# The first stage of an attention-times-mixture kernel, rearranged by groups of four token tiles

## The edit

The first stage goes by groups of four token tiles (512 tokens). Loads of x and of the weights alternate in pieces of four tiles, and the weights lie whole in a space that is free at that time. Each tile of x is normalised in place, split into its two f16 parts before it is turned (rounded part by ScalarE, remainder by GpSimd), and the two parts are turned as eight f16 transposes into one PSUM bank, which one VectorE copy takes out; the same parts go to the DRAM table, through four buffers instead of two. Projection tiles go token group by token group; TensorE begins them when four weight tiles and four x tiles are turned, and the other turns stand one by one between projection tiles, in two banks of their own. The router's logits come after 16 projection tiles. The four large writes of zeros to DRAM are issued between the stores of later projection tiles. The value tiles' evictions alternate with the row maxima of the first two heads, and on TensorE the scores of these heads stand between value tiles. VectorE's second half of the splits of the last eight weight tiles stands among the routing steps.

```diff
...
+        at = 2 * S
+        qk_f, qk_p, x16 = [], [[], []], []
         for i in range(4):
-            v, at = carve(at, [P, D]); wst.append(v)
-        for i in range(2):
-            v, at = carve(at, [P, D]); xn.append(v)
+            v, at = carve(at, [P, 2, D], F16); x16.append(v)
...
+        w_raw = v_flat[:, 0:(RQ + RO) * D].rearrange("p (r d) -> p r d", d=D)
...
+        def w_pos(r):
+            return r if r < 4 else 4 + r if r < 8 else 17 + r
+
+        def x_pos(t):
+            return 4 + t if t < 4 else 9 + t
+        R_POS, NTURN, TB = 12, RQ + RO + 1 + NT, 2
+        VAL_DONE = 9 + NT + 6
...
+            load_x(0)
+            load_w(0)
+            load_x(1)
+            sp.dma_start(slope[:, :], slopes.partition_broadcast(P)).then_inc(const_ld[3], 16)
             sp.dma_start(qk_bias[:, :], qkv_b[0:2 * D].rearrange("(r p) -> p r", p=P),
                          allow_slow_non_contiguous=True).then_inc(const_ld[0], 16)
+            load_w(1)
+            sp.dma_start(rwst[:, :], router_w).then_inc(const_ld[4], 16)
+            load_x(2)
+            load_x(3)
+            load_w(2)
+            load_w(3)
             sp.dma_start(v_bias[:, :], qkv_b[2 * D:3 * D].partition_broadcast(P)).then_inc(const_ld[1], 16)
             sp.dma_start(o_bias[:, :], out_b.partition_broadcast(P)).then_inc(const_ld[2], 16)
-            sp.dma_start(slope[:, :], slopes.partition_broadcast(P)).then_inc(const_ld[3], 16)
-            sp.dma_start(rwst[:, :], router_w).then_inc(const_ld[4], 16)
-
-            for s in range(4):
-                sp.dma_start(wst[s], qkvw_t[:, s, :]).then_inc(wst_ld[s], 16)
-            with sp.Fori(0, RQ // 4 - 1) as g:
-                for s in range(4):
-                    sp.wait_ge(tp_full, g * 4 + (s + 1))
-                    sp.dma_start(wst[s], qkvw_t[:, bass.ds(g * 4 + (s + 4), 1), :].rearrange("p r d -> p (r d)"))\
-                        .then_inc(wst_ld[s], 16)
-            for s in range(RO):
-                sp.wait_ge(tp_full, RQ + s - 3)
-                sp.dma_start(wst[s], outw_t[:, s, :]).then_inc(wst_ld[s], 16)
-
-            with sp.Fori(0, NT // 2) as g:
-                for s in range(2):
-                    sp.wait_ge(x_lo_ok, g * 2 + (s + 3))
-                    sp.dma_start(x_tab[bass.ds((g * 2 + s) * P, P), :], x16[s].rearrange("p j d -> p (j d)"))\
-                        .then_inc(x16_st[s], 16)
-            for s in range(2):
-                sp.wait_ge(x16_st[s], NT // 2 * 16 + 16)
+
+            def store_x(t):
+                sp.wait_ge(x_lo_ok, t + 1)
+                sp.dma_start(x_tab[t * P:(t + 1) * P, :], x16[t % 4].rearrange("p j d -> p (j d)"))\
+                    .then_inc(x16_st[t % 4], 16)
...
+            for t in range(4):
+                store_x(t)
+            for i in range(4):
+                store_x(4 + i)
+                store_qk(i)
...
+            for i in range(12, NPROJ):
+                store_qk(i)
+                if i == 14:
+                    sp.dma_start(slots.rearrange("(p a b) j -> p a (b j)", p=P, a=2),
+                                 zeros[:, 0:NB].unsqueeze(1).broadcast_to([P, 2, NB])).then_inc(blank_st, 16)
+                if i in (16, 18, 20, 22):
+                    k, half = (i - 16) // 4, (i - 16) // 2 % 2
+                    sp.dma_start(y_sum[k].rearrange("(t p) d -> p t d", p=P)[:, :, half * D // 2:(half + 1) * D // 2],
                                  zeros.unsqueeze(1).broadcast_to([P, NT + 1, D // 2])).then_inc(z_st, 16)
...
+            def turn_w(src, rows, pos):
+
+                pe.wait_ge(tp_lo, pos + 1)
+                view = bank[:, 5 + pos % TB, :].rearrange("p (c q) -> p c q", c=C)
                 for c in range(C):
                     last = pe.transpose(view[:, c, 0:rows], src[0:rows, c * P:(c + 1) * P], ident[0:rows, 0:rows])
-                return last.then_inc(tp_full, 1)
-
-            with pe.Fori(0, RQ // 4) as g:
-                for s in range(4):
-                    pe.wait_ge(wst_ld[s], g * 16 + 16)
-                    pe.wait_ge(tp_lo, g * 4 + (s + 1))
-                    turn(wst[s], P, s % 2)
-            for s in range(RO):
-                pe.wait_ge(wst_ld[s], (RQ // 4 + 1) * 16)
-                pe.wait_ge(tp_lo, RQ + s + 1)
-                turn(wst[s], P, s % 2)
-            pe.wait_ge(const_ld[4], 16)
-            pe.wait_ge(tp_lo, NI_W + 1)
-            turn(rwst, E, 0)
-            with pe.Fori(0, NT // 2) as g:
-                for s in range(2):
-                    pe.wait_ge(xn_ok, g * 2 + (s + 1))
-                    pe.wait_ge(tp_lo, g * 2 + (NI_R + s + 1))
-                    turn(xn[s], P, (1 + s) % 2)
-            pe.wait_ge(tp_lo, NI + 2)
+                last.then_inc(tp_full, 1)
...
+            def turn_x(t):
+
+                pe.wait_ge(tp_lo, x_pos(t) + 1)
+                pe.wait_ge(x_lo_ok, t + 1)
+                view = bank[:, 5 + x_pos(t) % TB, :].bitcast(F16).rearrange("p (c q) -> p c q", c=2 * C)
+                for c in range(2 * C):
+                    last = pe.transpose(view[:, c, :], x16[t % 4][:, c // C, c % C * P:(c % C + 1) * P], identh[:, :])
+                last.then_inc(tp_full, 1)
...
+            def qk_tile(i):
+
+                r, g = i % 8, i // 8
+                pe.wait_ge(tp_lo, max(w_pos(r), x_pos(SUB * g + SUB - 1)) + 1 + TB)
+                pe.wait_ge(proj_free, i + 1)
+                for c in range(C):
+                    ins = three(bank[:, i % 4, :], lambda i: wT[i][:, c, r, :],
+                                lambda j: xT[j][:, c, SUB * g:SUB * (g + 1), :].rearrange("p t q -> p (t q)"),
+                                c == 0, c == C - 1)
+                ins.then_inc(proj_full, 1)
+
+            pe.wait_ge(wst_ld[0], 16)
+            for r in range(4):
+                turn_w(w_raw[:, r, :], P, w_pos(r))
+            pe.wait_ge(pch, 3)
+            for t in range(4):
+                turn_x(t)
+            pe.wait_ge(wst_ld[1], 16)
+            for r in range(4):
+                qk_tile(r)
+                turn_w(w_raw[:, 4 + r, :], P, w_pos(4 + r))
+            pe.wait_ge(const_ld[4], 16)
+            turn_w(rwst, E, R_POS)
+            for r in range(4, 8):
+                qk_tile(r)
+                turn_x(r)
+            for i in range(8, 16):
+                qk_tile(i)
+                turn_x(i)
+            pe.wait_ge(tp_lo, x_pos(NT - 1) + 1 + TB)
             for t in range(NT):
                 for c in range(C):
                     ins = three(bank[:, 4, t * E:(t + 1) * E], lambda i: xT[i][:, c, t, :],
                                 lambda j: rT[j][:, c, :], c == 0, c == C - 1)
             ins.then_inc(logits_ok, 1)
...
+            pe.wait_ge(wst_ld[2], 16)
+            pe.wait_ge(wst_ld[3], 16)
+            for r in range(8):
+                qk_tile(16 + r)
+                turn_w(w_raw[:, 8 + r, :], P, w_pos(8 + r))
+                if r == 3:
+                    pe.wait_ge(pch, 4)
+                    pe.wait_ge(mask_ok, 1)
+                    m16 = mask16.rearrange("p t e -> p (t e)")
+                    pe.matmul(bank[:, 4, :], tri16, m16, start=True, stop=True)
+                    pe.matmul(bank[:, 7, :], ones16, m16, start=True, stop=True).then_inc(cnt_ok, 1)
+            for r in range(8):
+                qk_tile(24 + r)
...
+            pe.wait_ge(proj_free, NPROJ + 4)
+            pe.wait_ge(tp_lo, NTURN + TB)
+            pe.wait_ge(rt, VAL_DONE)
+            for t in range(4):
+                v_tile(t)
             for k in range(QT):
                 scores(0, 0, 0, k)
-            scores(1, 0, 1, 0)
+                v_tile(4 + k)
             shift_rows(0, 0)
-            scores(1, 0, 1, 1)
+            for k in range(QT // 2):
+                scores(1, 0, 1, k)
+                v_tile(12 + k)
+            pe.wait_ge(v_free, NT + 4)
+            pe.wait_ge(consts_ok, 16 * NL)
...
+            def w_hi(r):
+                act.wait_ge(tp_full, w_pos(r) + 1)
+                act.activation(wT[0][:, :, r, :], bank4(5 + w_pos(r) % TB), ACT.Copy, scale=SW).then_inc(tp_hi, 1)
+
+            def x_first(t):
+
+                act.wait_ge(xn_ok, t + 1)
+                act.wait_ge(x16_st[t % 4], t // 4 * 16 + 16)
+                if t >= 4:
+                    act.wait_ge(tp_full, x_pos(t - 4) + 1)
+                act.activation(x16[t % 4][:, 0, :], o_all[:, t, :], ACT.Copy).then_inc(x_hi, 1)
+
+            def take_qk(i):
+                r, s = i % 8, i % 4
+                act.wait_ge(proj_full, i + 1)
+                act.wait_ge(qkf_free, i + 1)
+                act.activation(qk_f[s], bank[:, s, :], ACT.Identity, scale=qk_scale[:, r:r + 1],
+                               bias=qk_bias[:, r:r + 1]).then_inc(proj_free, 1)
+                act.wait_ge(proj_free, i + 5)
+                act.wait_ge(qk_st[s], i // 4 * 32 + 16)
+                act.activation(qk_p[0][s], qk_f[s], ACT.Copy).then_inc(qk_hi, 1)
+
+            deviation(0)
```

(242 more changed lines are left out.)

72 lines of the change are left out of this document (20 added, 52 removed).

## The computation

```python
xn = layernorm(x)                          # x: (2, 1024, 512), 2048 tokens
# attention: 16 heads of 32, causal, alibi
qkv = xn @ qkv_w.T + qkv_b                 # qkv_w: (1536, 512)
scores = q @ k.T / sqrt(32) + slope * (pos_k - pos_q), masked where pos_k > pos_q
s = (softmax(scores) @ v) @ out_w.T + out_b
# mixture: 32 experts, the best 8 of each token, hidden width 192
probs = softmax(xn @ router_w.T); rw, sel = top_k(probs, 8); rw /= sum(rw)
f = sum over e of (silu(xn @ w_gate[e]) * (xn @ w_up[e])) @ w_down[e] * w_e
out = x + s * silu(f)
```

## Baseline

| what | before |
| --- | --- |
| median of 3 runs (lowest, highest) | 1414.63 us (1413.36, 1420.67) |
| the profiled execution's own time | 1419.13 us |
| span in the profile | 1417.4 us |
| TensorE matmul busy | 1187.6 us, 84% |
| TensorE weight load busy | 680.7 us, 48% |
| VectorE busy | 852.8 us, 60% |
| ScalarE busy | 698.9 us, 49% |
| GpSimd busy | 632.7 us, 45% |
| DMA, mean | 195 GB/s |

### Profiler output for the unedited kernel

The page is one execution under the profiler, slowest core; times in us unless marked ns, Lnnn a source line. Parts: engine busy times, 40 slices in busy tenths (PEclk is TensorE's granted clock), DMA queues, the critical chain, the costliest instruction groups (busy, mean ns, idle before and its releaser), DMA issues.

```text
span 1417.4 us, 33065 instructions
## 1 busy us (share of the span) xinstructions
PE 1187.6 (84%) x8838; PEld 680.7 (48%) x8839; DVE 852.8 (60%) x2162; ACT 698.9 (49%) x1253; POOL 632.7 (45%) x544
## 2 busy tenths in 40 slices
PE   3478995878777777778799999999999999999455
PEld 2343442445444444444455555555555555555222
DVE  5569013687777878778455555555555555455578
ACT  2444510667677767777544444444444444444121
POOL 2335460275666000001166666666666666575100
PEclk9999997898999999999999999999999999999888
DMA  7266303378687787887588889898998888886586
GB/s 234 87 207 206 104 30 100 100 232 231 201 248 226 230 243 215 238 234 232 204 202 204 215 211 213 222 223 188 223 222 214 210 209 215 171 148 118 143 224 204
DMA packets 160994, 275.78 MB, mean 195 GB/s; under 512 B 22593, under 2 KB 89537, under 8 KB 156737
## 3 DMA queue, kind: packets, MB, share of 16 engines
q1 hardware_dynamic: 121024, 191.36, 42.9%
q0 software_dynamic: 39936, 84.05, 29.9%
HBM read 164.74 MB, written 110.40 MB: 194 GB/s over the span
## 4 chain that ended last, share of the span: by engine, by line
PE 41%; DMA 4%; SPq 3%; issue 2%; DVE 1%; POOL 0%; ACT 0%; DVEq 0%; ACTq 0%; POOLq 0%
PE bank L622 29%; PE bank L763 6%; PE bank L795 2%; PE bank L796 2%; PE bank L782 2%; DMA y_sum<-scratch,row_idx 2%; SPq L553 1%; DMA scratch<-y_sum 1%; DMA scratch<-x_parts,tok_idx 1%; SPq L562 1%; SPq L558 0%; DVE scratch L1366 0%; DVE scratch L1363 0%; DVE scratch L1359 0%; SPq L554 0%
## 5 line engine op out<-in xcount | busy, mean ns | idle before, releaser
L622 PE MATMUL bank<-xT_all,scratch 128*128 x2400 | 471.4, 338 | 7.5 <-SPq L525 4.6
L1494 POOL DMA_INDIRECT y_sum<-scratch,row_idx x160 | 253.9, 1587 | 168.4 <-DVE scratch L1311 100.9
L622 PEld LDWEIGHTS bank<-xT_all,scratch 128*128 128x128 f16 x2400 | 223.7, 98 | 136.7 <-issue 15.2
L1212 DVE CUSTOM_DVE_ANT_0 scratch<-bank,scratch 128x1024 f32<-128x1024 f32 (+7 forms) x256 | 193.1, 755 | 102.9 <-PE bank L676 101.3
L913 ACT ACTIVATE scratch<-bank,k_bias 128x1024 f32<-128x1024 f32 (+7 forms) x256 | 187.5, 738 | 60.0 <-PE bank L700 54.1
L1485 POOL DMA_INDIRECT scratch<-x_parts,tok_idx x160 | 160.0, 1000 | 114.1 <-PE bank L763 42.3
L718 PE MATMUL bank<-scratch 128*64 128x128 f32 (+3 forms) x960 | 202.6, 444 | 1.8 <-ACT scratch L913 1.7
L1289 DVE SCALAR_TENSOR_TENSOR scratch<-scratch,bank 128x192 f32<-128x192 f32 x160 | 56.6, 354 | 240.7 <-ACT scratch L963 240.7
L958 ACT ACTIVATE scratch<-bank 128x1024 f16<-128x1024 f16 x160 | 163.7, 1024 | 50.8 <-PE bank L763 47.5
L1467 POOL DMA_INDIRECT slot_list<-o_all x128 | 130.3, 1018 | 51.7 <-issue 34.6
L963 ACT ACTIVATE scratch<-bank 128x192 f32<-128x192 f32 x160 | 53.0, 331 | 151.7 <-PE bank L622 151.6
(11 more groups left out here) (162 smaller groups left out, 1663.5 us busy)
## 6 DMA issues: line engine op xcount, KB each, us to landing
w_parts<-xT_all SPq DMA_DIRECT2D x29, 1280.0 KB, 5.8
xT_all<-w_parts SPq DMA_DIRECT2D x29, 768.0 KB
xT_all<-w_parts SPq DMA_DIRECT2D x29, 512.0 KB
wT<-in_L_ffn_w_gate_dram SPq DMA_DIRECT2D x32, 384.0 KB
wT<-in_L_ffn_w_up_dram SPq DMA_DIRECT2D x32, 384.0 KB
y_sum<-scratch SPq DMA_DIRECT2D x4, 2176.0 KB, 16.5
qk_parts<-scratch SPq DMA_DIRECT2D x64, 128.0 KB, 1.8
wT<-in_L_ffn_w_down_dram SPq DMA_DIRECT2D x32, 256.0 KB
```

The source lines that it names most:

```text
L622: ins = pe.matmul(o, aT(i), b(j), start=first and k == 0, stop=last and k == 2, **kw)
L1212: dve.tensor_tensor_reduce(tb[:, at_:at_ + keys], s_[:, 0:keys], alibi[hh][:, S - keys:S], -1.0 / SS, 3.0e38, ALU.add, ALU.min, mn[:, i:i ...
L1494: pool.indirect_dma_start(y_sum[b % 2], bass.IndirectOffsetOnAxis(ap=row_idx[:, b:b + 1].bitcast(U32), axis=0), ysb[b % 4], None, compute_ ...
```

## Measured

Run time went down by 4.3%.

The changed kernel took 1356.44 us in the median of 4 runs (1352.69 to 1358.88), against 1416.1 us (1413.36 to 1420.67, 4 runs) for the kernel before beside it: ratio 0.957, 95% interval 0.954 to 0.961, so 59.7 us less. The profiled execution took 1354.06 us, its span is 1352.3 us.

What follows compares the result with a forecast made beforehand. The kernel was taken as bound by order, not work, up to the first transposed scores. Terms summed to 42 us saved, raised to 45 us as waits may hide: 1369 us, 8 times in 10 between 1355 and 1387 us.

Steps and rivals of the forecast that it cites:

- The first projection at 25 us, 64 us earlier: Start of the first projection tile: needing only a quarter of x and weights and eight turns, about 25 us, saving 64 us.
- Given back between the projection tiles, 32 us: Among projection tiles: 12 weight and 12 x turns at 1.1 us each, plus 6 us for logits and router's turn.
- 10 us of waits beside the projections: Projection stage: 10 us of waits allowed beside 86.0 us of projection matmuls, where 8.5 us had been before.
- Values and scores, 9 us: From first value tile to first transposed scores: 56 us instead of 65.4 us, 9 us less.
- Nothing later changes: Behind the first transposed scores: no change, so the lead gained up to there is kept.
- the 2 us for two moved score tiles: At the first transposed scores: two score tiles that stood behind that point now stand ahead of it, 2 us.
- The strongest way to a slower kernel, two round trips of eviction for each turn: 24 turns between projections: each holds TensorE for two 1.9 us round trips, 65 us more, 1435 us; slower by over 0.5%: 0.03.

## Looking back

### Why the prediction was right, and where its terms were off

The kernel before did its first stage in phases, and TensorE waited in each for what the next one needed; the change puts independent work into those waits. That is the main cause of the 59.7 us: the first projection tile begins at 24.6 us instead of 89.4 us and the first value tile at 140.6 us instead of 183.9 us. The runs split the gain into four pieces. With all turns put ahead of the projections again, and the splits behind them out of the routing steps, the kernel took 1376.15 us instead of 1356.44 us: the placement of the turns is worth about 20 us, the largest piece. With the values put ahead of the heads' loads and scores again it took 1368.64 us: about 12 us. With the writes of zeros issued at once it took 1364.52 us, and the values began 7.0 us later: 7 to 8 us. With these three undone together it took 1400.6 us, still 16.5 us less than the kernel before (1417.12 us beside it). That is the turn phase itself. It begins at 9.6 us instead of 20.2 us, when the first weights land, which are loaded behind a quarter of x and no longer behind all of it; and it takes 57.9 us up to the first projection tile, where the kernel before needed 63.9 us up to the end of its turns. Which of the changes left in that run (f16 turns of parts split beforehand, four buffers, the order by token groups) makes it quicker was not isolated. No single piece carries the gain.

The mechanism of the forecast held, its size less well: the measured 1356.44 us lie 1.4 us above the lower end of the stated range, and a second set of runs had 1354.43 us in the median, just below it, so some luck was in it. Its sum had 42 us; the two profiled spans differ by 65.1 us. Of the 23 us between, 12 lie ahead of the values (116.0 us from the first projection tile to the first value tile instead of 128 us), 3 in the values and first scores, 6 in what follows, and the rest in the mixture and the closing stage.

- **The first projection at 25 us, 64 us earlier: right.** It began at 24.6 us instead of 89.4 us.
- **Given back between the projection tiles, 32 us: too much, and the main reason why more came than was forecast.** The term that was mis-sized is the turn, priced at 1.1 us by its row in the kernel before. Doubling the turns showed 0.43 us each, by a pace of 3.46 us for a tile with a doubled turn, 3.03 us with a single one. For the 24 turns of that sum this is 10.3 us instead of 26.4 us. The price was read from turns that TensorE did alone, with nothing behind them to run into, and at half its rate: a row of a weight turn was mostly 1.12 us long there and is 0.60 us between the tiles (and 1.12 us again in a short stretch of the changed kernel where the granted clock was 0.57), and the mean of one of its matmuls fell from 432 ns to 273 ns (25 to 48 us of the changed kernel). That the rate makes this step, and not the company of the tiles, shows where all turns were put first: with waits on either side, but at a granted clock of 1.00 (58 to 66 us), the last weight turns took 1.16 to 1.26 us a pair. The remaining step from 0.60 to 0.43 us is the overlap of a turn's end with the next tile.
- **10 us of waits beside the projections: about right in size.** The waits marked in the timeline between the first projection and the first value tile come to 10.6 us, the longest 4.42 us for a weight split whose second half VectorE did only behind some 6 us of routing steps, and 3.27 us for a copy of x. The 6.8 us of idle time that the zeros' writes had caused are gone; issued at once they cost 7.0 us again.
- **Values and scores, 9 us: right in kind, too small.** From the first value tile to the first transposed scores it took 52.8 us instead of 65.4 us. The sum allowed 11 us for 12 tiles of scores; by their rows they took 5.7 us, none more than 0.62 us where the first had taken 1.06 us before. TensorE did not lose its clock there: the granted clock was 1.00 from 140 to 193.5 us.
- **"Nothing later changes": wrong, by some 5 us in the profiled executions; the 2 us for two moved score tiles: about right.** From the first transposed scores to the first turn of the mixture it took 438.3 us before and 430.2 us after. The first head alone went from 19.5 to 14.0 us. About 2.7 us of these 5.5 us are the two score tiles that stood there before (the rows at 250.62 and 252.69 us below, with the wait between them): the sum had set 2 us for them. The other 2.7 us are the clock, by an estimate from lining up the rows of both kernels: from 259.9 us on they keep the same pace, 9.07 us to the eviction of the head's output before and 9.06 us after, and all of the difference lies ahead of that. In the kernel before TensorE's granted clock was 0.50, the lower of its two levels (1.2 of 2.4 GHz), between 228 and 258 us, behind its wait for the heads' loads; with the values put ahead of the scores again it was 0.56 between 183 and 214 us, and the first head took 19.0 us, the two score tiles back in it. The Trainium skill's page "TensorE: Matmul & The Clock Gate", section "HAM oscillation — how this bites in real kernels", says that a wait for data between bursts of matmuls brings the clock down and that the next burst starts at the lower rate; both traces agree. The remaining 2.6 us lie in heads that differ from one execution to the next, and were not isolated.
- **The strongest way to a slower kernel, two round trips of eviction for each turn: it did not occur.** Tile and turn follow each other at 3.03 us, and the evictions of both fit into that.

The rows of the two score tiles in the kernel before, with the first row behind them, from the timeline of TensorE:

```profile
250.62 0.85 PE L676 MATMUL bank<-scratch 96*64 96x512 f16 x4
252.69 0.74 PE L676 MATMUL bank<-scratch 96*64 96x512 f16 x4 [1.21 <-DVE mn L1212]
253.22 0.64 PE L700 MATMUL bank<-scratch 120*64 120x512 f16 x2
```

The windows of the kernel before show the loss of the clock. Behind the bounds and the length stand busy time and count of PE, PEld, DVE, ACT and POOL, then the granted clock, the DMA share and GB/s:

```profile
178.00:228.00 50.00, 46.07 (x213) 20.54 (x211) 11.07 (x16) 6.35 (x9) 22.23 (x24) 1.00 0.07 23
228.00:258.00 30.00, 15.50 (x76) 5.35 (x78) 12.02 (x32) 3.49 (x4) 0.00 (x0) 0.50 0.50 145
258.00:280.00 22.00, 17.76 (x178) 10.66 (x174) 15.93 (x44) 16.80 (x27) 9.15 (x9) 0.99 0.26 78
```

### What to carry to other kernels

When a phase leaves TensorE idle half of the time, do not price its work by its rows: what it costs between dense matmuls can be far less, here 0.43 us instead of 1.1 us, because it overlaps and because TensorE is then at its full clock. When phases are merged, follow the saving at the points between stages, since the start of a stage may move by 65 us and its end by 43 us. Large writes that nobody waits for yet should be spread among the small stores that somebody does wait for.

### What the runs showed of the hardware

TensorE turned at half rate at the start, although the windows give a granted clock of 1.00 there: in the changed kernel the first projection tile, at 24.6 us, was 4.74 us long and the next one 2.75 us, and its first two weight turns, at 9.6 us, took 1.94 us together, later ones 0.60 us each. In a stretch with a granted clock of 0.57 (100 to 104 us) a weight turn was 1.12 us long, as long as those of the kernel before; that stretch lies mostly at 1.2 GHz. In the run with the turns doubled the column does show it: the first projection tile took 4.67 us there, and the granted clock was 0.50 from 23 to 27 us. So the durations, not the column, tell the clock of the first microseconds. The two windows of the changed kernel:

```profile
24.00:29.00 5.00, 4.42 (x12) 1.62 (x13) 2.98 (x13) 0.00 (x0) 0.00 (x0) 1.00 1.05 391
...
100.00:104.00 4.00, 3.34 (x11) 1.79 (x12) 2.49 (x4) 0.60 (x1) 0.00 (x0) 0.57 1.01 329
```

Turns alone brought the clock up. With all of them put first TensorE did nothing but transposes up to 66.9 us; its granted clock was 0.55 from 51 to 58 us and 1.00 from 58 to 66 us, and a pair of weight turns took 1.94 to 2.12 us before 34 us and 1.16 to 1.26 us after 58 us.

A turn in f16 of a tile's two parts (eight transposes) cost TensorE as much as one in fp32 of the whole tile (four): rows of 0.61 and 0.60 us between tiles.
